# A later router and other banks in an attention and mixture-of-experts layer

## What was changed

In the router, x2 is turned and the logits are made in the unused quarter of the scores' banks S[0] at the start of the next body (units 0 and 2). ScalarE copies the logits to SBUF, and VectorE takes the maxima and indices before and after the fifth reduction of that body. Numbering and scatter come a body later, so there is one body more. The wait of the maxima for the logits' readers goes. In the experts, the lags are one for the first three tiles, growing to two and five; each layer has three banks; there are 8 load buffers, and 9 places for an expert's weights, copied two tiles ahead. Row numbers for the loads are one word each. In the last stage, one add moves from VectorE to ScalarE, and TensorE multiplies into an unused half of G while the last four sends land, then adds the residual of the first half chunk.

```diff
-    HR = 3
+    LR = 8
+    EX = 9
+    TR = 4
+    HR = 5
...
+    def lag_1(k):
+        return 1 if k < 3 else 2
+    def lag_2(k):
+        return min(5, 2 + k // 3)
+    def tiles_at(s, lag):
+        return [k for k in range(max(0, s - 6), s + 1) if is_tile(k) and k + lag(k) == s]
...
+        x2_turned = S[0][:, :].rearrange("p (a q) -> p a q", a=2)[:, :, T + P:T + P + P]
+        logits_made = S[0][:, T + P:T + P + TT * E].rearrange("p (i e) -> p i e", i=TT)
+        assert TT == 2 and T + 2 * P <= 512
+        hidden = (S[0][:, 0:FC * P], S[0][:, 512:512 + FC * P], S[1][:, 0:FC * P])
+        result = (S[1][:, 512:512 + D], M[0][:, 0:D], M[1][:, 0:D])
...
-            for t in range(B + 6):
+            for t in range(B + 7):
                 body(t, t % R, t // R)
         def run_tiles(eng, body):
-            for s in range(TILES + 5):
+            for s in range(TILES + 6):
...
+            def first_row(s):
+                return sp.value_load(block_row[0:1, bass.ds(s, 1)]).with_bounds(min_val=0, max_val=E * REGION)
+            first_rows = [first_row(s) for s in range(XR)]
...
-                    wait_apart(sp, rows_turned, s - XR + 1, ids_copied)
-                    sp.dma_start(rows[:, q], sorted_rows[bass.ds(n * P, P)]).then_inc(rows_in[q], 16)
+                    if s % 2 == 0:
+                        wait_apart(sp, ids_copied, min(s + 1, TILES - 1) - LR + 1)
+                    sp.dma_start(rows[:, s % LR], sorted_rows[bass.ds(n, P)]).then_inc(rows_in[s % LR], 16)
...
-                if is_tile(s - 5):
-                    slot = (s - 5) % YR
-                    pool.wait_ge(y_biased, s - 4)
+                if is_tile(s - 6):
+                    slot = (s - 6) % YR
+                    pool.wait_ge(y_biased, s - 5)
...
+                    if u == 0 and on(t - 6):
+                        act.wait_ge(x2T_ready, t - 5)
+                        act.copy(x2T[:, (r - 6) % R].rearrange("p (i q) -> p i q", i=TT), x2_turned).then_inc(x2T_copied, 1)
+                    if u == 2 and on(t - 6):
+                        act.wait_ge(gate_ready, t - 5)
+                        after(act, index_done, TT * (t - 6))
+                        act.copy(logits[:, :, :], logits_made).then_inc(logits_copied, 1)
...
-                    if u == 6 and on(t - 5):
-                        act.wait_ge(x2T_ready, t - 4)
-                        act.copy(x2T[:, (r - 5) % R], M[0][:, 0:T]).then_inc(x2T_copied, 1)
...
-                    after(act, h_ready, FC * (s - HR + 1))
-                    act.copy(rows_t[:, s % HR], (G, O)[s % 2][:, 0:P]).then_inc(rows_copied, 1)
-                if is_tile(s - 2):
-                    after(act, layer2_done, s - 2 - HR + 1)
+                    after(act, h_ready, FC * (s - TR + 1))
+                    act.copy(rows_t[:, s % TR], (G, O)[s % 2][:, 0:P]).then_inc(rows_copied, 1)
+                for k in tiles_at(s, lag_1):
+                    after(act, layer2_done, k - HR + 1)
+                    act.wait_ge(h_ready, FC * (k + 1))
                     for f in range(FC):
-                        act.wait_ge(h_ready, FC * (s - 2) + f + 1)
-                        act.activation(hT[:, (s - 2) % HR, f], hidden[s % 2 * FC + f], ACT.Gelu,
-                                       bias=expert_now[:, (s - 2) % XR, AT_B1 + f:AT_B1 + f + 1]).then_inc(gelu_done, 1)
+                        act.activation(hT[:, k % HR, f], hidden[k % 3][:, f * P:f * P + P], ACT.Gelu,
+                                       bias=expert_now[:, k % EX, AT_B1 + f:AT_B1 + f + 1]).then_inc(gelu_done, 1)
...
+                act.activation(var_eps3[:, half], moments3[:, half, :, 1], ACT.Identity, bias=eps[:, 0:1]).then_inc(moe_var, 1)
...
+                    dve.wait_ge(logits_copied, t - 5)
+                    for i in range(TT):
+                        dve.max(top_v_all[:, t - 6, i], logits[:, i]).then_inc(top_done, 1)
+                    wait_apart(dve, top_done, TT * (t - 5))
+                    for i in range(TT):
+                        dve.max_index(top_i[:, i], top_v_all[:, t - 6, i], logits[:, i]).then_inc(index_done, 1)
+                    dve.wait_ge(index_done, TT * (t - 5))
+                    dve.tensor_tensor(chosen[:, :, :, :], top_i[:, :, 0:2, None].broadcast_to([P, TT, 2, E]),
+                                      expert_no[:, None, None, :].broadcast_to([P, TT, 2, E]), ALU.is_equal).then_inc(chosen_done, 1)
                 reduce(4)
+                if on(t - 6):
+                    dve.wait_ge(chosen_done, t - 5)
+                    with nc.allow_low_precision("zeros and ones"):
+                        dve.tensor_reduce(both[:, (t - 6) % 2, 0:TT], chosen[:, :, :, :].rearrange("p i k e -> p i e k"), X,
+                                          ALU.add).then_inc(both_done, 1)
                 if on(t - 4):
                     invert_sums(0)
                 if on(t - 4):
                     invert_sums(1)
                 if on(t - 4):
                     normalise_heads(1)
-                if on(t - 5):
-                    dve.wait_ge(gate_ready, t - 4)
-                    logits = M[0][:, T:T + TT * E].rearrange("p (i e) -> p i e", i=TT)
...
+                for k in range(3) if s == 0 else [s + 2] if is_tile(s + 2) else []:
+                    if k % XR == 0:
+                        word[0] = experts_of(dve, k // XR)
+                    e = expert(word[0], k % XR)
+                    after(dve, y_biased, k - EX + 1)
+                    dve.tensor_copy(expert_now[:, k % EX], experts[:, bass.ds(e * SIZE, SIZE)]).then_inc(expert_ready, 1)
                 if is_tile(s - 1):
                     after(dve, sent[(s - 1) % YR], 16 * ((s - 1) // YR))
                     dve.wait_ge(rows_turned, s)
                     dve.tensor_copy(y_rows[:, (s - 1) % YR, D:ROW].bitcast(U32),
-                                    rows[:, (s - 1) % XR, D:ROW].bitcast(U32)).then_inc(ids_copied, 1)
-                if is_tile(s - 5):
-                    dve.wait_ge(layer2_done, s - 4)
-                    dve.tensor_tensor(y_rows[:, (s - 5) % YR, 0:D], M[(s - 5) % 2][:, 0:D], expert_now[:, (s - 5) % XR, AT_B2:AT_W2],
+                                    rows[:, (s - 1) % LR, D:ROW].bitcast(U32)).then_inc(ids_copied, 1)
+                for k in tiles_at(s - 1, lag_2):
+                    dve.wait_ge(layer2_done, k + 1)
+                    dve.tensor_tensor(y_rows[:, k % YR, 0:D], result[k % 3], expert_now[:, k % EX, AT_B2:AT_W2],
...
-                dve.tensor_scalar(var_eps3[:, half], moments3[:, half, :, 1], EPS, None, ALU.add).then_inc(moe_var, 1)
+                if c >= NCH - 2:
+                    dve.tensor_scalar(var_eps3[:, half], moments3[:, half, :, 1], EPS, None, ALU.add).then_inc(moe_var, 1)
...
-                    if on(t - 6):
-                        pe.wait_ge(chosen_done, t - 5)
...
+                    if u == 0 and on(t - 6):
+                        pe.wait_ge(exp_done, min(NP * s + n - 1, NP * B))
+                        pe.wait_ge(x2_done, t - 5)
+                        after(pe, logits_copied, t - 6)
+                        for i in range(TT):
+                            last = pe.transpose(x2_turned[:, i], x2[:, (r - 6) % R, 0, i, 0:D], ident[:, :])
+                        last.then_inc(x2T_ready, 1)
+                    if u == 2 and on(t - 6):
+                        pe.wait_ge(exp_done, min(NP * s + n - 1, NP * B))
+                        pe.wait_ge(x2T_copied, t - 5)
+                        for i in range(TT):
+                            last = pe.matmul(logits_made[:, i], x2T[:, (r - 6) % R, i * P:i * P + P], gate_t[:, :],
+                                             start=True, stop=True)
+                        last.then_inc(gate_ready, 1)
...
-                    if u == 7 and on(t - 5):
-                        pe.wait_ge(x2T_copied, t - 4)
-                        for i in range(TT):
-                            last = pe.matmul(M[0][:, T + i * E:T + i * E + E], x2T[:, (r - 5) % R, i * P:i * P + P], gate_t[:, :],
-                                             start=True, stop=True)
-                        last.then_inc(gate_ready, 1)
...
-                    if u == 6 and on(t - 5):
-                        pe.wait_ge(x2_done, t - 4)
-                        if on(t - 2):
-                            pe.wait_ge(m_reduced, NM * (t - 1))
-                        after(pe, chosen_done, t - 5)
-                        for i in range(TT):
-                            last = pe.transpose(M[0][:, i * P:i * P + P], x2[:, (r - 5) % R, 0, i, 0:D], ident[:, :])
-                        last.then_inc(x2T_ready, 1)
...
-                    pe.wait_ge(rows_in[q], 16 * (turn + 1))
+                    pe.wait_ge(rows_in[s % LR], 16 * (s // LR + 1))
                     after(pe, rows_copied, s - 1)
-                    pe.transpose((G, O)[s % 2][:, 0:P], rows[:, q, 0:D], ident[:, :]).then_inc(rows_turned, 1)
-                if is_tile(s - 2):
```

(127 more changed lines are left out.)

35 lines of the change are left out of this document (12 added, 23 removed).

## The program it belongs to

```python
# x: (16, 256, 128); 16 heads of 8; 14 experts of 128 -> 256 -> 128, two per row
qkv = x @ w_qkv
attn = softmax(causal(q @ k.T / sqrt(8)))
proj = (attn @ v) @ w_proj + b_proj
y = layernorm(proj + x) * ln_gamma + ln_beta
x = layernorm(x + y)                          # "x2" in the kernel
probs = softmax(x @ gate_w.T)                 # 14 logits a row
w, e = the two largest of probs, w over their sum
out_j = gelu(x @ w1[e_j] + b1[e_j]) @ w2[e_j] + b2[e_j]
out = layernorm(x + clip(x + w_0 * out_0 + w_1 * out_1, -100, 100))
```

## Where the time went without the edit

| what | value |
|---|---|
| median of three runs | 458.57 us |
| profiled execution, its own time | 457.4 us |
| its span | 455.7 us |
| mean granted TensorE clock | 0.909 of 2.4 GHz |
| attention body, from the start of its sixth reduction (179.88) to that of the next body's (195.26) | 15.38 us |
| VectorE busy, 60 to 260 us, in five stretches of 40 us | 32.52, 31.81, 33.46, 31.90, 31.40 us of 40 |
| starts of the sends at 404.34, 405.63, 406.92 | 1.29 us apart |
| weight loads of 256-column residual products at 411.38 and 411.81 | 0.43 us apart |
| last send issued, first load of results issued | 417.22, 419.60 us |

### Profiler output for the unedited kernel

The page is one execution under the profiler, slowest core; times in us unless marked ns, Lnnn a source line. Parts: engine busy times, 40 slices in busy tenths (PEclk is TensorE's granted clock), DMA queues, the critical chain, the costliest instruction groups (busy, mean ns, idle before and its releaser), DMA issues. The chain is left out here.

```text
span 455.7 us, 12846 instructions
## 1 busy us (share of the span) xinstructions
PE 354.0 (78%) x4156; PEld 256.1 (56%) x4156; DVE 309.1 (68%) x963; ACT 280.7 (62%) x685; POOL 301.6 (66%) x480
## 2 busy tenths in 40 slices
PE   5457898989898998899887974318998889794960
PEld 3234556556555565566554542207997788781860
DVE  6745677797788778877977744454776666560496
ACT  2115658777867776777666673216998798770064
POOL 7412446777877787778767788742777777775281
PEclk9658999999999999999999898556999999998795
DMA  4422233434444334443421040033333333320853
GB/s 135 118 71 68 73 98 86 115 110 108 111 116 113 105 98 127 107 117 96 112 81 56 25 68 24 23 112 78 104 104 100 97 96 95 96 63 19 257 164 116
DMA packets 72975, 44.02 MB, mean 97 GB/s; under 512 B 13234, under 2 KB 68932, under 8 KB 72797
## 3 DMA queue, kind: packets, MB, share of 16 engines
q1 hardware_dynamic: 66650, 33.11, 27.7%
q0 software_dynamic: 4640, 9.36, 6.2%
q10 hardware_dynamic: 1618, 0.73, 0.6%
HBM read 18.54 MB, written 12.36 MB: 68 GB/s over the span
## 5 line engine op out<-in xcount | busy, mean ns | idle before, releaser
L1014 DVE TENSOR_REDUCE row_max<-M 128x4 f32<-128x1024 f32 (+1 forms) x96 | 117.1, 1220 | 30.5 <-PE M L1339 29.4
L775 ACT ACTIVATE probs<-S 128x768 f32<-128x768 f32 x128 | 102.4, 816 | 43.9 <-PE S L1308 29.6
L730 POOL DMA_INDIRECT results<-tile_rows x77 | 79.2, 1028 | 34.4 <-issue 19.8
L695 POOL DMA_INDIRECT sorted_rows<-x,row_no x64 | 65.5, 1024 | 34.2 <-DVE row_no L1046 22.6
L1333 PE MATMUL M<-k_stack,q_stack 64*128 64x128 bf16 (+1 forms) x512 | 39.9, 257 | 31.2 <-DVE row_max L1014 28.8
L1199 DVE COPY probs<-experts 128x642 f32 x77 | 46.1, 600 | 23.8 <-DVE tile_rows L1208 21.7
L668 POOL TENSOR_SCALAR_AFFINE_SELECT probs<-probs 128x256 f32<-128x256 f32 x128 | 49.2, 409 | 14.7 <-ACT probs L775 14.2
L1534 PE MATMUL M<-probs,hT 128*128 128x128 f32 x308 | 51.2, 289 | 8.7 <-DVE tile_rows L1208 7.4
L1358 PE MATMUL O<-probs,diag 128*32 128x256 f32 (+1 forms) x1024 | 55.3, 335 | 1.4 <-DVE row_chosen L1059 1.4
L871 ACT ACTIVATE hT<-S,probs 128x128 f32<-128x128 f32 x154 | 48.6, 364 | 2.8 <-PE S L1527 1.6
L1534 PEld LDWEIGHTS M<-probs,hT 128*128 128x128 f32 x308 | 40.6, 192 | 15.3 <-issue 9.7
(11 more groups left out here) (218 smaller groups left out, 714.7 us busy)
## 6 DMA issues: line engine op xcount, KB each, us to landing
q_stack<-diag SPq DMA_DIRECT2D x96, 64.0 KB
k_stack<-diag SPq DMA_DIRECT2D x85, 64.0 KB
tile_rows<-sorted_rows SPq DMA_DIRECT2D x77, 64.5 KB, 1.9
experts<-in_L_ffn_w_dram SPq DMA_DIRECT2D x28, 128.0 KB
xin<-in_L_attn_target_dram SPq DMA_DIRECT2D x16, 128.0 KB, 3.3
xres<-in_L_attn_target_dram SPq DMA_DIRECT2D x16, 128.0 KB, 3.4
out_dram<-probs SPq DMA_DIRECT2D x8, 256.0 KB, 2.3
q_stack<-results SPq DMA_DIRECT2D x7, 256.0 KB, 3.1
```

Of the source, the lines that this page charges most:

```text
L695: pool.indirect_dma_start(sorted_rows, bass.IndirectOffsetOnAxis(ap=row_no[:, q * 2 * TT + n:q * 2 * TT + n + 1], axis=0), x2[:, q, n % 2, ...
L730: pool.indirect_dma_start(results, bass.IndirectOffsetOnAxis(ap=y_rows[:, slot, D:ROW].bitcast(U32), axis=0), y_rows[:, slot, 0:D], None, ...
L775: act.activation(probs[:, n].rearrange("p (a q) -> p a q", a=2), S[n % 2][:, :].rearrange("p (a q) -> p a q", a=2)[:, :, 0:T + P], ACT.Exp ...
L1014: dve.tensor_reduce(row_max[:, (r - 2) % R, :, g0:g0 + ng, half], M_both[:, :].rearrange("p (a h k) -> p a h k", a=2, h=ng), X, ALU.max).t ...
```

## Forecast, written ahead of the run

The prediction took attention to be bound by the serial loop through the M banks, and the experts by GpSimd's sends. It summed 458.6 + 8 + 0.5 - 3.5 = 463.5 us and predicted 463 us, range 450 to 472.

## On the chip

The kernel now needs 4.7% more time.

The changed kernel takes 480.46 us (median of 9 runs, 478.36 to 482.00), against 458.87 us of the kernel before on the same chip (10 runs, 457.56 to 460.23). The ratio is 1.0467, with a 95% interval of 1.0442 to 1.0493: slower by 21.6 us.

A forecast was written before the change was run, and what follows sets the result against it.

The forecast's parts named there:

- M's serial loop: Attention stage: TensorE refills both M banks only after VectorE's reduction; VectorE's other work fits that gap or lengthens the body.
- VectorE's 1.71 us wait for the gate: End of attention body: removing it gives back only about 0.4 us, since the new body's first maxima wait for other work.
- the cost per body: Attention: an estimated 0.7 us more in each of 12 bodies with both maxima and logits, +8 us.
- gave back 0.4 us at the end of the body: Attention body's end: about 0.4 us saved by taking the logits' work out.
- 1.2 + 0.6 - 0.4: Attention body: 1.2 us VectorE work around fifth reduction, gate's 0.62 us before third maxima, about 0.4 us given back.
- the drain: After the attention bodies: the extra drain body should cost under 1 us; +0.5 in the sum.
- the experts: Experts' stage, limited by GpSimd sending a tile every 1.28 us: shorter first lags and third bank together -3.5 us.
- shorter first lags: Experts' stage: sends should start about 2 us earlier.
- The third bank: Experts' stage: removes part of the 3.7 us by which 77 sends exceeded 76 steps.
- the end: Last stage: filling products keep the clock but delay the gather, which then runs faster; 0 us net.

## Afterwards

### Why the time rose, and why the prediction missed its size

**The main cause** is the router's new place in the attention bodies. With the router alone put back, and all else of the change kept, the kernel took 457.8 us against 458.0 us before (ratio 1.0003, interval 0.9976 to 1.0030); with the whole change it took 480.5 us against 458.9. The twelve bodies that have both maxima and logits' work grew from 15.38 to 17.04 us in the median, and by 20.2 us together.

**The loop.** Six times a body TensorE fills both M banks with scores whose row maxima are wanted, VectorE reduces them in 1.22 us, and only then can TensorE fill them again. The Trainium skill, page "PSUM — Partial Sum Buffer", section "PSUM bank collisions raise a hardware error", says that two engines must be kept apart by bank and quadrant (32 partitions), whichever addresses they touch. The traces agree in that no refill starts before the reduction's end (188.53 us after 188.48 in the kernel before); no run here shows a collision itself. Three things were put on its path. The gate's 0.62 us of products, which make the logits, came to stand ahead of the projection and the third maxima, which before were ready just when the second reduction ended: that step grew by 0.60 us. VectorE's maxima, indices and comparison of the logits came between the fourth and fifth reduction, where VectorE had no pause: that step grew by 0.88 us. Another 0.16 us is at the end of the body, where x2's turn (its transpose on TensorE) now stands in front of the first maxima.

**The first two were shown alone.** With the gate two units later, in a gap where TensorE waited for VectorE, the step that the gate had lengthened fell back to 1.94 us, the body to 16.44 and the kernel to 474.7 us (one run). With VectorE's part at the end of the body the step that it had lengthened fell back to 1.91 us, the body to 16.08 and the kernel to 468.9 us (one run). With both the body was 15.48 us and the kernel took 461.2 us against 458.0 (ratio 1.0070, interval 1.0044 to 1.0096). The turn and the logits still used the scores' banks there, a body later, so neither the sharing nor the delay made the loss in the bodies. The share of x2's turn was not taken out by itself; it is read from the timelines.

**Right in the prediction:** slower; M's serial loop as the limit; and that taking away VectorE's 1.71 us wait for the gate gives nothing in itself. That wait ended beside another chain, from the last reduction through the shift's turn and two ScalarE copies to weighted values, scores and the next maxima on TensorE. When the gate's wait went, VectorE waited 1.87 us for the projection instead (median), and 1.17 us for M.

**Wrong: the cost per body.** The prediction had 0.7 us more per body, 8 us in all; measured were 1.66 us and 20.2 us. (The forecast's terms add up to 463.6 us and not to its 463.5, which changes nothing.) The term was mis-sized in two places. First, it gave back 0.4 us at the end of the body, but the step across the end grew by 0.16 us. From the sixth reduction to the weighted values that follow the shift's turn, the time did fall, by 0.20 us (4.03 to 3.83 us). From there to the next body's first reduction it rose by 0.36 us (1.51 to 1.87 us), because the turn of x2, 0.44 us on TensorE, now stands on that path. The prediction put this at nothing. Second, its 0.7 us was less than the sum of its own terms, 1.2 + 0.6 - 0.4 = 1.4 us, as if gaps would take up half of it. They took up little. The third maxima of the kernel before started at 188.53 us, 0.05 us after the end of the second reduction (187.25 + 1.23) and with the projection running right up to them, so TensorE had next to no slack there, and 0.60 of the gate's 0.62 us counted. Of VectorE's 1.2 us, the part ahead of the fifth reduction, 1.02 us before, cost 0.88 us; the sum behind it, 0.20 us, cost 0.02 us.

**Wrong, smaller: the drain.** One more drain body was to cost under 1 us. The stretch from the last reduction to the first load of expert rows grew by 1.8 us (50.12 to 51.91 us), and by 1.75 us in the kernel with both the gate and VectorE's part moved; with the router put back it was 49.42 us.

**Wrong, smaller: the experts.** Predicted was -3.5 us, about 2 of them from shorter first lags. These gave 1.5 us: the first send came 7.09 us after the first load instead of 8.63 us. The third bank gave nothing: the 77 sends took 101.52 us against 101.36, so the 3.7 us above 76 steps of the send's own pace, part of which it was to remove, stayed. (They are 3.7 us with a step of 1.285 us; with the prediction's 1.28 they would be 4.1.) GpSimd was the limit before and stayed it: 60 of the 76 steps between sends were about 1.29 us, against 58 before.

**Wrong, smaller: the end.** Predicted was 0: the filling products would delay the first product on loaded results by as much as the faster clock gives back. They kept TensorE busy until 449.2 us, though the results had been requested at 442.8 and, going by the 2.7 us that they took before, were there at about 445.5 (an estimate). The first gathered product so came 6.8 us after the request instead of 2.7. From the last send to the end it took 39.66 us against 38.48; with the fill taken out again, on the kernel with the router put back, 38.37 us (one trace, where five with the fill had 39.61 to 39.67). VectorE's first work on the results came 3.1 us later with the fill, and 1.3 us of that were left at the end. This and the experts' gain of 1.4 us about cancel, in line with the kernel with the router put back, which equals the one before.

**Not of the change:** the spans of the profiled executions differ by 24.4 us, the medians by 21.6. Of the 2.8 us between them, 2.5 us are in the start (told in the last section).

### What to carry to other kernels

Where two engines pass one buffer back and forth, list for each hand-over which of them arrives last and by how much. An operation is free only in the engine that arrives first, and only up to that margin: the same 0.62 us of products cost 0.60 us ahead of the third refill and nothing two units later. The end of the loop body deserves the same list: what moves away from it shortens it only if it stood on the chain that ends last, and what is put on that chain counts in full. A wait at the end of a loop body is worth removing only if nothing else ends beside it; look at the start of the next body's first instruction, not at the wait. Products that keep the clock up have to end when the data arrive.

### What the runs showed of the hardware

TensorE's clock rose at different times in executions whose instructions are the same up to there. The kernel with VectorE's part moved and the kernel with the gate moved too do not differ before 60 us. Windows of 38 to 42 and 42 to 46 us, first of the former and then of the latter (length, busy us and instructions of TensorE, its weight loads, VectorE, ScalarE and GpSimd, then granted clock, DMA share, GB/s):

```profile
38.00:42.00 4.00, 2.42 (x32) 1.52 (x28) 3.04 (x3) 2.24 (x3) 1.15 (x1) 0.50 0.31 78
42.00:46.00 4.00, 4.00 (x43) 2.51 (x40) 2.20 (x2) 1.18 (x2) 0.77 (x3) 0.50 0.41 104
```

```profile
38.00:42.00 4.00, 2.20 (x32) 1.51 (x32) 3.39 (x4) 2.12 (x5) 1.15 (x1) 1.00 0.33 84
42.00:46.00 4.00, 2.49 (x45) 1.34 (x49) 1.51 (x2) 2.43 (x5) 1.83 (x5) 1.00 0.40 102
```

At 0.50 (1.2 GHz) the same products take longer, and the third body's first reduction started at 50.21 us in the one and 47.42 us in the other. Over seven profiled kernels it lay between 47.42 and 50.21 us, in no order that the edits explain. The Trainium skill, page "TensorE: Matmul & The Clock Gate", section "Part 1: The HAM clock gate", says that the warm-up varies from run to run, and calls its cost under 1% of a typical span. The traces agree in the spread: 2.8 us are 0.6% here. A difference of 2 us between two single profiles is therefore no finding until the stage is known.
